# Two projections of the context moved from the attentions that use them to an earlier attention

## The chip, the cores and the metric

The kernel runs on one core of a Trainium2 chip, as one launch. The metric is device time in microseconds (us) of a whole execution. Three executions of the kernel before took 1496.79, 1498.08 and 1498.58 us: the median is 1498.08. The profiled execution is a fourth one.

## The reference

A decoder of two layers, batch 2, 512 tokens, width 256, with a context `ctx` of 2 x 1024 tokens. Six blocks, each added to its input behind a layer norm:

```python
x = x + yat_attention(layernorm(x))            # 16 heads of 16, keys from x
x = x + cross_attention(layernorm(x), ctx)     # 16 heads of 16, keys from ctx, biases
x = x + experts_top2(layernorm(x))             # 8 experts, 2 per token by a gate
x = x + window_attention(layernorm(x))         # 16 heads of 16, 128 tokens back
x = x + wide_cross_attention(layernorm(x), ctx)# 8 heads of 64, keys from ctx
x = x + experts_hash(layernorm(x))             # 8 experts, 2 per token by a hash
```

The first attention weighs a key by (1 + dot)^2 / (0.1 + 1 - dot) of normalised queries and keys, the others by a softmax. Both cross attentions project the same context: `k = ctx @ Wk + bk` and `v = ctx @ Wv + bv` with 256 columns, and `k = ctx @ Wk`, `v = ctx @ Wv` with 512 columns in the wide one. Neither depends on x.

## The kernel before, in words

Every block is a few stages, and a stage ends before the next begins. The tags in the tile names say which: `ya` is the first attention, `xa` the cross attention, `f` the top-2 experts, `wa` the window attention, `c` the wide attention, `g` the hash experts. Of each 16-head attention there are a norm (`yan`), a projection (`yap`), the attention proper (`yaa`) and an output (`yao`).

Products that need full precision are made of three: each operand is split into a high part (rounded to `fp32r`) and a low part (the rest), and TensorE multiplies high by high, low by high and high by low (`matmul3`, L94 to L96). Weights are split in the norm: ScalarE rounds (L286), VectorE subtracts (L264), after a wait for all weights that are to be split.

`stage_project` (L307) makes values (VectorE adds the bias, L425) and, in `yap`, normalises queries and keys (L448). Queries and keys then go in chunks of 512 columns through TensorE and are cut into three bf16 parts by VectorE, ScalarE (L398) and POOL (L486 and L491), which SyncE stores and loads again as stacks of rows.

`stage_attend` (L523) works in units of 128 by 1024 scores: 64 units in `yaa`, 128 in `xaa`, in eight groups of heads and batch. TensorE makes scores (L699), ScalarE and VectorE turn them into weights (in `yaa` Ln L762, Exp L765 and a multiplication on VectorE L832; in `xaa` Exp L755), and TensorE multiplies by the values (L726) some units later. In `xaa` and `waa` TensorE also has side tasks between a unit's pieces, above all the maxima of the next group (L677 and VectorE's L817); in `yaa` there are none. A group's sums are finished on VectorE in `yaa` (`sums_before`, `sums_after`) and on POOL in the others (L635 to L638). At the end of `yaa` SyncE writes the blanks (`blank_slots`, L1320): it fills the two scratch arrays into which the experts later sort tokens. `stage_out` (L879, products L890) makes eight output tiles after `yaa` (four after the others, whose first four are side tasks).

`stage_wide` (L953) works in eight pairs of heads of eight units each. `side_tasks` (L967) puts tasks of the coming pairs at the units: `q`, `k`, `v` (projections of the pair after next, or of the next two pairs' values), `max` (16 of the next pair, two or more per unit from unit 0 to 4), `rows` (the maxima laid into the queries as an extra row), `den` and `out`. All engines meet these tasks in the same order. ScalarE makes the high part and a shifted copy, the "twin", of queries and keys (L1154, L1160), VectorE the low part (L1199), the values' copy (L1203), the maxima (L1206) and the division by the sums (L1236 to L1238). POOL adds up the weights over units (L1043).

```python
out += [(kind, p + 2, c) for kind, c, at in (("q", 0, 4), ("k", 0, 5), ("k", 1, 6)) if i == at]
```

This line sets that queries are projected at unit 4 and keys at units 5 and 6.

## Time and profile before

| what | us |
|---|---|
| median of three executions | 1498.08 |
| profiled execution | 1496.66 |
| its span | 1494.9 |
| `yan`, `yap` | 0 to 25.9, to 75.1 |
| `yaa`, `yao` | 75.1 to about 232, to 249.2 |
| `xan`, `xap` | to 262.4, to 295 |
| `xaa` | to about 541 |
| norm of the wide attention, `cn` | 956.2 to 971 |
| wide attention, `c` | 971 to 1257 |

Over the span TensorE (PE) is busy 1186.4 us (79%), VectorE (DVE) 938.7 (63%), ScalarE (ACT) 720.2 (48%) and POOL 447.4 (30%). These shares are averages over stages that are limited by different engines, so a stage is to be read by its own windows. "PEclk" is the clock that TensorE was granted, as a share of its full 2.4 GHz: 0.50 is 1.2 GHz. Times in timelines are counted from the span's start.

### The profile page before, as it was taken

To read this page: it belongs to the slowest core of one execution; us is meant where nothing else is said; L and a number is where in the kernel's file an instruction comes from. 1 tells how busy PE (TensorE), PEld (TensorE's weight loads), DVE (VectorE), ACT (ScalarE), POOL (GpSimd) and SP (SyncE) were. 2 spreads that over 40 slices of the span, in tenths; PEclk is the share of its full clock that TensorE was granted. 3 is DMA by queue.
4 is the path that set the end of the run, shared out by engine and by line. 5 is a ranking of instruction groups with operands and counts; after the bars stand their busy time and mean duration, and the time that the engine had idled before them with its cause. 6 is when DMAs were issued, how large, how long until landed. Compare 5 with 4: busy or idle time off the path is not lost. (4 is left out here: it accounts for less than half of the span.)

```text
span 1494.9 us, 21396 instructions
## 1 busy us (share of the span) xinstructions
PE 1186.4 (79%) x7228; PEld 765.0 (51%) x7228; DVE 938.7 (63%) x1751; ACT 720.2 (48%) x990; POOL 447.4 (30%) x386
## 2 busy tenths in 40 slices
PE   5467775889999959788846499379999996199995
PEld 4300004712223239788846377355555543199995
DVE  6657775587887625476647575456777663455664
ACT  3299992426665734343312245344555342454551
POOL 2320000451121124412253424225555464520014
PEclk9666568969999987999977699779999998589998
DMA  4341701541210012433230630100000000542324
GB/s 129 105 106 47 157 0 35 179 75 33 63 33 1 2 32 86 135 109 99 71 131 29 169 74 15 57 1 1 1 1 1 1 1 3 166 142 96 114 89 145
DMA packets 94793, 102.21 MB, mean 68 GB/s; under 512 B 16097, under 2 KB 84594, under 8 KB 93922
## 3 DMA queue, kind: packets, MB, share of 16 engines
q1 hardware_dynamic: 85762, 81.93, 19.9%
q0 software_dynamic: 4752, 13.09, 2.5%
q10 hardware_dynamic: 4176, 5.82, 1.4%
q8 instruction: 64, 1.05, 0.3%
q14 instruction: 39, 0.32, 0.1%
HBM read 72.47 MB, written 28.21 MB: 67 GB/s over the span
## 5 line engine op out<-in xcount | busy, mean ns | idle before, releaser
L755 ACT ACTIVATE xaa_probs<-xaa_sc 128x1024 f32<-128x1024 f32 x128 | 127.5, 1022 | 101.0 <-PE xaa_sc L699 100.0
L817 DVE TENSOR_REDUCE xaa_mx<-xaa_side 128x1 f32<-128x512 f32 x256 | 157.8, 683 | 24.6 <-PE xaa_side L677 23.6
L1043 POOL TENSOR_TENSOR c_total<-c_total,c_probs 128x1024 f32<-128x1024 f32 x48 | 117.2, 2441 | 73.4 <-ACT c_probs L1172 72.2
L832 DVE SCALAR_TENSOR_TENSOR yaa_probs<-yaa_sc,yaa_lnb 128x1024 f32<-128x1024 f32 x64 | 78.0, 1224 | 55.0 <-ACT yaa_lnb L765 55.0
L1172 ACT ACTIVATE c_probs<-c_sc 128x1024 f32<-128x1024 f32 x64 | 65.6, 1024 | 95.5 <-PE c_sc L1101 95.1
L677 PE MATMUL xaa_side<-xa_kst,xa_qst 96*128 96x512 bf16 x256 | 101.3, 412 | 8.6 <-DVE xaa_mx L817 7.0
L699 PE MATMUL yaa_sc<-ya_qst,ya_kst 96*128 96x512 bf16 x128 | 59.1, 563 | 52.5 <-DVE yaa_probs L832 40.0
L1206 DVE TENSOR_REDUCE c_mx<-c_side 128x1 f32<-128x512 f32 x128 | 83.7, 687 | 22.1 <-PE c_side L1069 22.0
L699 PE MATMUL xaa_sc<-xa_qst,xa_kst 98*128 98x512 bf16 x256 | 91.6, 387 | 6.0 <-issue 4.0
L765 ACT ACTIVATE yaa_lnb<-yaa_lnb,yat_peak 128x1024 f32<-128x1024 f32 x64 | 73.5, 1148 | 2.1
L677 PEld LDWEIGHTS xaa_side<-xa_kst,xa_qst 96*128 96x128 bf16 x256 | 25.2, 99 | 94.4 <-DVE xaa_mx L817 82.0
L699 PEld LDWEIGHTS yaa_sc<-ya_qst,ya_kst 96*128 96x128 bf16 x128 | 8.5, 108 | 122.3 <-DVE yaa_probs L832 94.3
L762 ACT ACTIVATE yaa_lnb<-yaa_sc,yat_one 128x1024 f32<-128x1024 f32 x64 | 70.2, 1096 | 0.0
L1114 PE MATMUL c_acc<-c_probs,c_v 128*64 128x512 f32 x256 | 68.6, 616 | 0.2
L726 PE MATMUL xaa_acc<-xaa_probs,xa_vaug 128*32 128x512 f32 x512 | 68.0, 604 | 0.4 <-ACT xaa_probs L755 0.4
L1917 POOL TENSOR_TENSOR f_cell_l<-f_raw,f_cell_h 128x768 fp32r<-128x768 f32 x18 | 33.1, 1841 | 115.2 <-ACT f_cell_h L2096 115.2
L635 POOL TENSOR_TENSOR xaa_den<-xaa_den,xaa_rec 128x512 f32<-128x512 f32 x8 | 10.2, 1273 | 185.2 <-ACT xaa_rec L772 185.2
L1961 PE MATMUL f_up<-f_cell_h,f_xs_h 128*128 x184 | 54.6, 297 | 12.4 <-POOL f_cell_l L1917 12.4
L1069 PE MATMUL c_side<-c_k,c_q 128*128 128x512 f32 x128 | 55.0, 465 | 9.2 <-DVE c_k L1199 9.2
L2103 ACT ACTIVATE f_act_t<-f_up 128x256 f32<-128x256 f32 x64 | 24.0, 376 | 77.0 <-PE f_up L1963 76.9
L1651 ACT ACTIVATE g_h<-g_up 128x512 f32<-128x512 f32 x44 | 26.2, 595 | 72.4 <-PE g_up L1550 72.4
L1497 POOL DMA_INDIRECT g_back<-g_work,g_ids x22 | 21.2, 964 | 124.5 <-DVE g_work L1766 119.9
(568 smaller groups left out, 3658.1 us busy)
## 6 DMA issues: line engine op xcount, KB each, us to landing
g_raw<-in_L_ffn_W SPq DMA_DIRECT2D x64, 256.0 KB, 3.4
f_raw<-in_L_ffn_w_gate SPq DMA_DIRECT2D x32, 128.0 KB, 2.3
f_raw<-in_L_ffn_w_up SPq DMA_DIRECT2D x32, 128.0 KB, 2.4
f_raw<-in_L_ffn_w_down SPq DMA_DIRECT2D x32, 128.0 KB, 2.5
xa_k_parts<-xap_kc SPq DMA_DIRECT2D x4, 768.0 KB, 3.7
xn<-f_sorted ACTq DMA_DIRECT2D x23, 130.0 KB, 2.2
f_sorted<-blank SPq DMA_DIRECT2D x1, 2944.0 KB, 12.5
g_rows<-g_sorted POOLq DMA_DIRECT2D x22, 130.0 KB, 2.6
```

Of the source, the lines that this page charges most:

```text
L677: last = nc.tensor.matmul(ps[:, :], qst[0:ROWS, h, qt * P:(qt + 1) * P], kst[0:ROWS, h, half * 512:(half + 1) * 512], start=True, stop=True)
L699: last = nc.tensor.matmul(ps[:, half * 512:(half + 1) * 512], kst[0:rows, h, kt * P:(kt + 1) * P], qst[0:rows, h, :], start=True, stop=True)
L726: last = nc.tensor.matmul(out[VW * j:VW * (j + 1), :], m.vaug[:, b * kt_n + kt, 4 * g + j, :], probs[:, (4 * quad + j) % PR, i * 512:(i + ...
L755: nc.scalar.activation(probs[:, u % PR, 0:cols], sc[u % NS][:, 0:cols], ACT.Exp, scale=float(D) ** -0.5).then_inc(probs_ready, 1)
L762: nc.scalar.activation(lnb[:, u % 3, :], sc[u % NS][:, :], ACT.Ln, bias=R.yat_one[:, 0:1], scale=-1.0)\
L765: nc.scalar.activation(lnb[:, u % 3, :], lnb[:, u % 3, :], ACT.Exp, bias=R.yat_peak[:, 0:1], scale=-1.0).then_inc(rec_done, 1)
L817: ins = nc.vector.tensor_reduce(out=out[:, i // 2 % 4, i // 8, i % 2:i % 2 + 1], in_=ps[:, :], op=ALU.max, axis=AX.X)
L832: nc.vector.scalar_tensor_tensor(out=probs[:, u % PR, :], in0=sc[u % NS][:, :], scalar=3.0 + YAT_EPS, in1=lnb[:, u % 3, :], op0=ALU.add, o ...
L1043: nc.gpsimd.tensor_tensor(out, probs[:, (u - 1) % PR, :] if kt == 1 else out, probs[:, u % PR, :], ALU.add).then_inc(summed, 1)
L1114: last = nc.tensor.matmul(acc[D1 * j:D1 * (j + 1), :], v[:, p // 2 % 2, kt, at:at + D1], probs[:, u % PR, j * 512:(j + 1) * 512], start=kt ...
L1172: nc.scalar.activation(probs[:, u % PR, :], sc[u % 2][:, :], ACT.Exp, scale=float(D1) ** -0.5)\
L1206: last = nc.vector.tensor_reduce(out=mx[:, p % 2, i // 8, i // 2 % 4, i % 2:i % 2 + 1], in_=ps[:, :], op=ALU.max, axis=AX.X)
```

## The change

1. `yap` also loads the wide attention's key and value weights (SyncE, two of 512 KB) and the cross attention's key weights. ScalarE copies them behind its work on the norms, and POOL subtracts, ahead of its share of the chunks. The split wide weights lie in the place of the normalised x, which is no longer needed by then.
2. `yaa` gets 40 side tasks of 6 matmuls of 512 columns, one at two of three units from unit 2: eight for the cross attention's keys (cut into three bf16 parts by VectorE and POOL), sixteen for the wide keys, sixteen for the wide values. VectorE takes each out of its one bank ahead of the unit's weights, and SyncE writes it to memory. Four output tiles become side tasks too, at units 46, 49, 52 and 55. One bank for the output remains where there were two. All groups' last sums go to POOL.
3. `yao` makes four tiles in place of eight.
4. `xan` and `xap` have no key weights and no key projection; the stacks of keys are loaded from the scratch array.
5. The blanks are written in `xaa`, behind the fifth group's loads on SyncE's queue.
6. `cn` splits the query weights only, and SyncE first loads the wide keys and values of the first pairs.
7. In `c` there are no projections of keys and values. Queries are projected at unit 5 in place of 4; ScalarE and VectorE make the keys' parts from the loaded keys at units 6 and 7 in place of 5 and 6. The division is cut in two, at units 5 and 7, and the first output's tiles go from pair 4 to pair 5.

The core of the diff (lines that are only "..." mark what is left out):

```diff
-    chunks = [(b, w, k, c) for b in range(B) for w, n in (("q", 1), ("k", keys // 512)) for k in range(KE)
-              for c in range(n)]
+    chunks = [(b, w, k, 0) for b in range(B) for w in ("q" if cross else "qk") for k in range(KE)]
...
+                    act.wait_ge(later_in, 16 * (3 + KE))
+                    act.wait_ge(v_mm, n_v)
+                    nc.scalar.activation(R.xnT.hi[:, :, :], wide_full[:, :, :], ACT.Copy).then_inc(later_high, 1)
+                    for k in range(KE):
+                        nc.scalar.activation(m.wk_cross[:, k, :].hi.rearrange("p (d h) -> p d h", d=D),
+                                             cross_full[:, k, :].rearrange("p (h d) -> p d h", d=D), ACT.Copy)\
+                            .then_inc(later_high, 1)
...
+                if kind == "yat":
+                    pool.wait_ge(later_high, 1)
+                    nc.gpsimd.tensor_tensor(R.xnT.lo[:, :, :], wide_full[:, :, :], R.xnT.hi[:, :, :].bitcast(FP32),
+                                            ALU.subtract)
+                    for k in range(KE):
+                        pool.wait_ge(later_high, 2 + k)
+                        part = m.wk_cross[:, k, :]
+                        nc.gpsimd.tensor_tensor(part.lo.rearrange("p (d h) -> p d h", d=D),
+                                                cross_full[:, k, :].rearrange("p (h d) -> p d h", d=D),
+                                                part.hi.rearrange("p (d h) -> p d h", d=D).bitcast(FP32), ALU.subtract)
...
+                if kind == "yat":
+                    for i, n in enumerate(("Wk", "Wv")):
+                        sp.dma_start(wide_full[:, :, i * H1 * D1:(i + 1) * H1 * D1],
...
+                if cross:
+                    for gr in range(G):
+                        load_stacks(sp, m, gr, "k")
...
-    NS, NA = (3, 2) if yat else (2, 1)
+    NS, NA = (3, 1) if yat else (2, 1)
...
+        later_tasks = [("parts", b, k * CHUNKS + c) for b in range(B) for k in range(KE) for c in range(CHUNKS)] + [
+            ("keys", b, g * CHUNKS + c) for b in range(B) for g in range(G) for c in range(CHUNKS)] + [
+            ("values", b, kt) for b in range(B) for kt in range(CT)]
...
+            if yat:
+                first, last = G * UPG + 14, G * UPG + 14 + 3 * ST
+                return [task for n, task in enumerate(later_tasks) if u == 2 + 3 * n // 2] + [
+                    ("out", 0, t) for t in range(ST) if u == first + 3 * t]
...
-                if yat:
-                    blank_slots(sp, R)
+                    if kind == "cross" and gr == G:
+                        blank_slots(sp, R)
...
+                        share = (due if piece == 1 else 0) if yat else (due + (piece if window else 2 - piece)) // 3
...
+                        nc.vector.tensor_scalar(high, ps[:, :], bias, None, ALU.add).then_inc(later_step, 1)
+                        dve.wait_ge(later_step, n + 1)
+                        nc.vector.scalar_tensor_tensor(out=rest, in0=ps[:, :], scalar=bias, in1=high, op0=ALU.add,
+                                                       op1=ALU.subtract).then_inc(side_done, 1)
...
+                        nc.vector.tensor_copy(later[:, at % 4, :], ps[:, :]).then_inc(side_done, 1)
...
-                def sums_after(gr):
-                    a, d, r = accs[:, gr % 2, :], den[:, gr % 2, :], rec[:, gr % 2, :]
-                    dve.wait_ge(den_rec, gr + 1)
-
-                    link(nc.vector.tensor_tensor(d, d, r, ALU.mult))
-                    link(nc.vector.scalar_tensor_tensor(out=d, in0=d, scalar=-2.0, in1=r, op0=ALU.add, op1=ALU.mult))
-                    nc.vector.tensor_tensor(m.outT[gr // G][:, gr % G, :], a, d, ALU.mult).then_inc(divided, 1)
...
-        stage_out(nc, R, tag, m.outT, w_out, range(0 if kind == "yat" else ST, NT))
...
+        stage_out(nc, R, tag, m.outT, w_out, range(ST, NT))
...
-        if p // 2 + 1 < PAIRS // 2:
-            out += [("v", p // 2 + 1, 2 * (p % 2) + k) for k, at in enumerate((5, 7)) if i == at]
         if p + 2 < PAIRS:
-            out += [(kind, p + 2, c) for kind, c, at in (("q", 0, 4), ("k", 0, 5), ("k", 1, 6)) if i == at]
-        if p == HP and i >= 6:
+            out += [(kind, p + 2, c) for kind, c, at in (("q", 0, 5), ("k", 0, 6), ("k", 1, 7)) if i == at]
+        if p == HP + 1 and i >= 6:
             out += [("out", 0, 2 * (i - 6) + k) for k in range(2)]
         return out
-    before += [("v", 0, i) for i in range(2)] + [("rows", 0, 0)] + [("v", 0, i) for i in range(2, 4)]
+    before += [("rows", 0, 0)]
...
+                        pe.wait_ge(side_done, number["q", p, 0] + 1)
+                        pe.wait_ge(k_low, CQ * (p + 1))
...
+                            act.wait_ge(k_in[p % 2], 16 * (p // 2 + 1))
+                            full = kraw[:, p % 2, i * 512:(i + 1) * 512]
...
+                            last = nc.vector.tensor_tensor(k1[other, slot, at], kraw[own, p % 2, at],
+                                                           k1[own, slot, at].bitcast(FP32), ALU.subtract)
+                        last.then_inc(k_low, 1)
...
+                def scale(p):
+                    dve.wait_ge(refined, p + 1)
+                    nc.vector.scalar_tensor_tensor(out=outT[:, p % HP, :], in0=acc_s[:, :], scalar=-1.0, in1=den[p % 2],
                                                    op0=ALU.mult, op1=ALU.mult).then_inc(divided, 1)
...
-                    if i == 4 and p >= 1:
+                    if i == 5 and p >= 1:
+                    if i == 7 and p >= 1:
+                        scale(p - 1)
...
+            def early(sp):
+                for i in range(2):
+                    load_keys(sp, R, kraw, k_in, i)
+                for i in range(2):
+                    load_values(sp, R, v, v_in, i)
+            stage_norm(nc, R, "cn", loads, splits=[(wq_full[:, :, :], wq[:, :, :])],
+                       setup=lambda s: ({}, {"sync": early}), whole=1)
```

The order of instructions shows three places. First ScalarE in the wide attention, the first pair and the beginning of the next before the change; `c_probs` are a unit's weights, `c_q` and `c_k` queries and keys in their parts, `c_side` the bank that TensorE's side tasks fill:

```order
L1172 ACTIVATE c_probs<-c_sc 128x1024 x5
L1154 ACTIVATE c_q<-c_side 64x512 x2
L1160 ACTIVATE c_q<-c_q 64x512 x2
L1172 ACTIVATE c_probs<-c_sc 128x1024
L1154 ACTIVATE c_k<-c_side 64x512 x2
L1160 ACTIVATE c_k<-c_k 64x512 x2
L1172 ACTIVATE c_probs<-c_sc 128x1024
L1154 ACTIVATE c_k<-c_side 64x512 x2
L1160 ACTIVATE c_k<-c_k 64x512 x2
```

Here five units' weights stand ahead of the queries' copies, and the keys' parts come from the bank. After the change, the same place on ScalarE; `c_kraw` are the keys as loaded:

```order
L1294 ACTIVATE c_probs<-c_sc 128x1024 x6
L1276 ACTIVATE c_q<-c_side 64x512 x2
L1282 ACTIVATE c_q<-c_q 64x512 x2
L1294 ACTIVATE c_probs<-c_sc 128x1024
L1276 ACTIVATE c_k<-c_kraw 64x512 x2
L1282 ACTIVATE c_k<-c_k 64x512 x2
L1294 ACTIVATE c_probs<-c_sc 128x1024
L1276 ACTIVATE c_k<-c_kraw 64x512 x2
L1282 ACTIVATE c_k<-c_k 64x512 x2
```

All three pairs of copies stand one unit later, and the keys' copies read memory in place of a bank.

Second VectorE in the wide attention, from the last maxima of a pair to the first of the next but one, before (`c_mx` and `c_mxm` are maxima, `c_total` the sums, `c_acc_s` the output before the division):

```order
L1206 TENSOR_REDUCE c_mx<-c_side 128x1 x7
L1222 TENSOR_TENSOR c_mxm<-c_mx 128x8
L1199 TENSOR_TENSOR c_q<-c_side,c_q 64x512 x2
L1236 TENSOR_TENSOR c_total<-c_total 128x512
L1237 SCALAR_TENSOR_TENSOR c_total<-c_total 128x512
L1238 SCALAR_TENSOR_TENSOR xn<-c_acc_s,c_total 128x512
L1203 COPY c_v<-c_side 128x512
L1199 TENSOR_TENSOR c_k<-c_side,c_k 64x512 x2
L1212 TENSOR_SCALAR c_q<-c_side 1x512 x2
L1199 TENSOR_TENSOR c_k<-c_side,c_k 64x512 x2
L1203 COPY c_v<-c_side 128x512
L1206 TENSOR_REDUCE c_mx<-c_side 128x1 x6
```

The keys' low parts are apart here, between them the copies of the values. The same place on VectorE after the change:

```order
L1331 TENSOR_REDUCE c_mx<-c_side 128x1 x7
L1347 TENSOR_TENSOR c_mxm<-c_mx 128x8
L1328 TENSOR_TENSOR c_q<-c_side,c_q 64x512 x2
L1361 TENSOR_TENSOR c_total<-c_total 128x512
L1362 SCALAR_TENSOR_TENSOR c_total<-c_total 128x512
L1337 TENSOR_SCALAR c_q<-c_side 1x512 x2
L1316 TENSOR_TENSOR c_k<-c_kraw,c_k 64x512 x4
L1367 SCALAR_TENSOR_TENSOR xn<-c_acc_s,c_total 128x512
L1331 TENSOR_REDUCE c_mx<-c_side 128x1 x6
```

The copies of the values are gone, the four low parts of the keys stand together with `c_kraw` as an operand, and the division's last step stands behind them.

Third TensorE at the start of the first attention, before (`yaa_sc` are scores, `yaa_acc` outputs):

```order
L699 MATMUL yaa_sc<-ya_qst,ya_kst 128x512 x16
L726 MATMUL yaa_acc<-yaa_probs,ya_vaug 32x512 x4
L699 MATMUL yaa_sc<-ya_qst,ya_kst 128x512 x4
L726 MATMUL yaa_acc<-yaa_probs,ya_vaug 32x512 x4
L699 MATMUL yaa_sc<-ya_qst,ya_kst 128x512 x4
```

Nothing but scores and products stands here. The same place on TensorE after the change (`yaa_side` is the bank of the side tasks):

```order
L796 MATMUL yaa_sc<-ya_qst,ya_kst 128x512 x6
L94 MATMUL yaa_side<-ctxT_h,ya_wk_cross_h 128x512
L95 MATMUL yaa_side<-ctxT_l,ya_wk_cross_h 128x512
L96 MATMUL yaa_side<-ctxT_h,ya_wk_cross_l 128x512
L94 MATMUL yaa_side<-ctxT_h,ya_wk_cross_h 128x512
L95 MATMUL yaa_side<-ctxT_l,ya_wk_cross_h 128x512
L96 MATMUL yaa_side<-ctxT_h,ya_wk_cross_l 128x512
L796 MATMUL yaa_sc<-ya_qst,ya_kst 128x512 x2
L94 MATMUL yaa_side<-ctxT_h,ya_wk_cross_h 128x512
```

Side tasks stand between the scores from the third unit on, before the first product.

## Rows read from the trace of the kernel before

**Rows 1.** Windows, first attention: us, PE, PEld, DVE, ACT, POOL busy (count), clock, DMA share, GB/s.
```profile
75.06:223.30 148.24, 106.84 (x368) 14.32 (x368) 99.86 (x109) 145.96 (x142) 7.61 (x9) 0.62 0.34 78
```

**Rows 2.** Timeline, TensorE, first attention: start, busy us, engine, operation, idle before.
```profile
94.03 1.94 PE L726 MATMUL yaa_acc<-yaa_probs,ya_vaug 128*32 128x512 f32 x8
...
97.43 0.60 PE L699 MATMUL yaa_sc<-ya_qst,ya_kst 96*128 96x512 bf16 x2 [0.60 <-DVE yaa_probs L832]
97.96 1.07 PE L726 MATMUL yaa_acc<-yaa_probs,ya_vaug 128*32 128x512 f32 x8
```

**Rows 3.** Windows, projection of the cross attention.
```profile
262.40:295.00 32.60, 30.81 (x170) 26.94 (x171) 14.97 (x28) 16.63 (x25) 14.01 (x12) 0.93 0.55 182
```

**Rows 4.** Windows, a wide pair, and the pair with the first output.
```profile
1041.50:1072.00 30.50, 30.47 (x144) 17.44 (x142) 23.66 (x32) 16.80 (x22) 17.07 (x8) 1.00 0.01 1
1133.00:1174.30 41.30, 41.01 (x184) 24.27 (x182) 25.34 (x36) 16.79 (x22) 17.03 (x8) 1.00 0.00 1
```

**Rows 5.** Timeline, TensorE, output of the first attention.
```profile
241.38 7.07 PE L890 MATMUL yao_y<-ya_wo,ya_out 128*128 128x256 f32 x32
```

**Rows 6.** Timeline, TensorE, projection of the cross keys.
```profile
275.95 0.39 PE L95 MATMUL xap_feat<-ctxT_l,xa_wkh 128*128 128x512 f32 x1
276.18 0.39 PE L96 MATMUL xap_feat<-ctxT_h,xa_wkl 128*128 128x512 f32 x1
```

**Rows 7.** Timeline, ScalarE, norm of the wide attention.
```profile
963.70 1.06 ACT L286 ACTIVATE c_wqh<-c_wq 128x1024 fp32r<-128x1024 f32 x1 [0.22 <-DMA c_wv<-in_L_xattn_Wv]
```

**Rows 8.** Timeline, VectorE, first projection.
```profile
46.92 0.76 DVE L425 TENSOR_TENSOR ya_vaug<-yap_v,ya_bv 128x256 f32<-128x256 f32 x2 [0.68 <-PE yap_v L96]
...
49.70 0.58 DVE L448 TENSOR_TENSOR yap_qk<-yap_qk,yap_lns 128x256 f32<-128x256 f32 x1
```

**Rows 9.** The page's costliest groups, POOL: count, busy us, mean ns of one, idle before.
```profile
L1043 POOL TENSOR_TENSOR c_total<-c_total,c_probs 128x1024 f32<-128x1024 f32 x48 | 117.2, 2441 | 73.4 <-ACT c_probs L1172 72.2
```

**Rows 10.** Timeline, all engines, a wide pair.
```profile
1056.95 0.69 DVE L1237 SCALAR_TENSOR_TENSOR c_total<-c_total 128x512 f32<-128x512 f32 x1
...
1057.13 2.76 POOL L1043 TENSOR_TENSOR c_total<-c_total,c_probs 128x1024 f32<-128x1024 f32 x1 [3.46 <-ACT c_probs L1172]
...
1057.68 2.76 DVE L1238 SCALAR_TENSOR_TENSOR xn<-c_acc_s,c_total 128x512 f32<-128x512 f32 x1
```

**Rows 11.** The page: ScalarE's group of the cross attention, and a blank's transfer.
```profile
L755 ACT ACTIVATE xaa_probs<-xaa_sc 128x1024 f32<-128x1024 f32 x128 | 127.5, 1022 | 101.0 <-PE xaa_sc L699 100.0
...
f_sorted<-blank SPq DMA_DIRECT2D x1, 2944.0 KB, 12.5
```

**Rows 12.** Windows, one us of that norm's loads.
```profile
960.00:961.00 1.00, 0.00 (x0) 0.00 (x0) 0.51 (x4) 0.33 (x2) 0.00 (x0) 0.58 1.08 375
```

**Rows 13.** Timeline, TensorE, a wide pair: values, product, keys, scores, rows.
```profile
1023.70 0.28 PE L94 MATMUL c_side<-c_wvh,ctxT_h 128*128 128x256 f32 x1
...
1025.22 1.08 PE L1114 MATMUL c_acc<-c_probs,c_v 128*64 128x512 f32 x4
1026.23 0.50 PE L94 MATMUL c_side<-ctxT_h,c_wkh 128*128 128x512 f32 x1
...
1027.72 0.40 PE L1100 MATMUL c_sc<-c_q,c_k 128*128 128x512 f32 x1
...
1028.74 1.48 PE L1076 MATMUL c_side<-ident,c_mxm 128*1 128x128 f32 x16
```

**Rows 14.** Windows, start of the wide attention.
```profile
977.24:980.66 3.42, 0.00 (x0) 0.00 (x0) 1.76 (x3) 3.31 (x6) 3.15 (x5) 1.00 0.00 0
980.66:984.08 3.42, 2.31 (x5) 1.29 (x5) 2.50 (x5) 0.80 (x2) 1.24 (x2) 0.50 0.02 5
...
987.49:990.91 3.42, 3.42 (x17) 2.73 (x15) 1.08 (x2) 2.34 (x4) 0.00 (x0) 1.00 0.00 0
```

**Rows 15.** Timeline, ScalarE, a wide pair.
```profile
1022.99 1.20 ACT L1154 ACTIVATE c_q<-c_side 64x512 fp32r<-64x512 f32 x2 [2.26 <-PE c_side L96]
1024.22 1.27 ACT L1160 ACTIVATE c_q<-c_q 64x512 fp32r<-64x512 f32 x2
```

More of the change, by code:

```diff
@@ L209, in stage_norm @@
         to_split = s.sem("to_split")
-        n_split = min(3, len(loads)) if splits else 0
+        n_split = min(whole, len(loads)) if splits else 0
         scale_ready, normed_odd = s.sem("scale_ready"), s.sem("normed_odd")
@@ L322, in stage_project @@
         qc = s.sb("qc", [P, PARTS, B, KE, S], BF16)
-        kc = s.sb("kc", [P, PARTS, B, KE, keys], BF16)
+        kc = None if cross else s.sb("kc", [P, PARTS, B, KE, keys], BF16)
         rest = s.sb("rest", [P, 2, 512])
@@ L608, in _ @@
                         place(gr)
-                for gr in range(GR):
+                if yat:
+                    for u in range(units):
+                        if u >= UPG and u % UPG == 0 and u // UPG - 1 + G < GR:
+                            load(u // UPG - 1 + G)
+                        for task in side_tasks(u):
+                            put_away(sp, *task)
+                    for n in range(4):
+                        sp.wait_ge(later_out[n], 16 * ((len(later_tasks) - n_parts + 3 - n) // 4))
+                    for n in range(2):
+                        sp.wait_ge(parts_out[n], 16 * (n_parts // 2))
+                for gr in range(0 if yat else GR):
                     if not yat and not window and gr + AHEAD < GR:
@@ L863, in _ @@
                     if yat:
+                        for _ in side_tasks(u + 1):
+                            side(n)
+                            n += 1
                         weights(u)
-                        if u >= 2 and after(u - 2) is not None:
-                            sums_after(after(u - 2))
                         continue
@@ L1047, in _, with side @@
             def _(pe):
-                def side(n):
-                    kind, p, i = order[n]
+                def side(task):
+                    kind, p, i = task
+                    if kind == "k":
+                        return
+                    n = number[task]
                     ps = side_ps[n % 3]
@@ L1118, in _ @@
                 for n in range(len(before)):
-                    side(n)
+                    side(order[n])
                 n = len(before)
@@ L1137, in _, with side @@
                 copies = [0]
-                def side(n):
-                    kind, p, i = order[n]
+                def side(task):
+                    kind, p, i = task
+                    n = number.get(task)
                     if kind == "den":
```

258 lines of the change are left out of this document (172 added, 86 removed).

## The prediction

> **What bounds the kernel now.** I read the windows by stage first, then the timelines of the places that the diff touches, and the page for counts. No engine bounds the whole span, so each stage is priced by itself.
>
> In the first attention (75.06 to 223.30) ScalarE is busy 145.96 of 148.24 us [rows 1]: 64 units of 148.24/64 = 2.3 us. TensorE is busy 106.84, at a mean granted clock of 0.62. A unit's half product (4 matmuls) takes 1.94/2 us early, where the clock is low, and 1.07/2 later; a unit's scores 0.60 [rows 2]. So TensorE needs about 0.60 + 0.53 = 1.1 us of each 2.3 at the full clock and about 2.0 at the half one.
>
> The projection of the cross attention is bound by TensorE: 30.81 of 32.60 us [rows 3]. So is a wide pair (two heads, eight units): TensorE 30.47 of 30.50, VectorE 23.66, POOL 17.07, ScalarE 16.80. Six of the eight pairs prepare the next heads like this; the one that also writes the first output lasts 41.30 [rows 4]. They make 5 x 30.50 + 41.30 = 193.8 us.
>
> **The change part by part.** The sum is made against the profiled execution, 1496.66 us (span 1494.9 and 1.8 around it), which lies 1.4 below the median of 1498.08.
>
> *Work that goes from stages bound by TensorE.* Four of the eight output tiles after the first attention: the 32 matmuls of out1 took 7.07 us [rows 5], so -7.1. Cross keys: 8 chunks of 6 matmuls of 512 columns, which start 0.23 us apart [rows 6], so 48 x 0.23 = -11.0. One weight split of 512 columns stood ahead of the transposed x: half of the 1.06 us of 1024 columns [rows 7] on ScalarE and as much behind it on VectorE, so -1.1 at most and 0 at least; I take -1.0. Together -19.1.
>
> *Splits added in the first projection.* ScalarE now copies the wide weights (128x2048) once the value projections are done, and POOL subtracts them before it goes on to its share of the chunks. ScalarE splits 128x1024 in 1.06 us [rows 7], so 2.1 after 46.92, where the last values are being read [rows 8], gives 49.0. POOL handles 128x1024 in 2441 ns [rows 9], so 4.9, until 53.9. VectorE's normalisation of queries and keys starts at 49.70 [rows 8] and has both inputs in SBUF. Whether it can run beside POOL is the first dispute: in the wide stage VectorE's L1238 with two SBUF inputs took 2.76 us, where its neighbour L1237 took 0.69, and it ended within 0.6 us of POOL's add [rows 10]. If POOL holds it off, it waits 53.9 - 49.7 = 4.2, and two POOL operations on 128x256 (a quarter of 2.44 each) add 1.3: +5.5. If not, the chunks wait for VectorE anyway: 0. I take +5.5, since [rows 10] is the nearest.
>
> *Side work in the first attention.* Forty tasks of 6 matmuls in 64 units: 6 x 0.23 x 40/64 = 0.86 us a unit. At the full clock TensorE then has 0.60 + 0.53 + 0.86 = 2.0 of 2.3 us, hidden behind ScalarE; at the half one about 3.6, not hidden. Low end 0. The product of 1.94 us shows the half clock at the start [rows 2]; for three units there (3.6 - 2.3) x 3 = 3.9, less what the score buffers lend: +3.5. The four output tiles put twelve units at some 2.6 us of TensorE; score buffers absorb most of 12 x 0.3: +1. Together +4.5; the high end is rival two. VectorE gets one or two evacuations from PSUM per task (0.76 for two 128x256 pieces [rows 8]) before a unit's weights: 99.86 of 148.24 was busy, so there is room. At the end POOL does the last sums in place of VectorE: four operations on 128x512, some half of 2.44 us each [rows 9], against three of 0.69 [rows 10], which gives +2.8 at most; one has a single input and may be quicker: +2.5 (low end 0).
>
> *Blanks.* They go from the end of the first attention to the cross attention, ahead of the seventh group's rows on the same SyncE queue. One transfer takes 12.5 us, two 25; a group of 16 units takes (127.5 + 101.0)/8 = 28.6 us of ScalarE's time [rows 11]. They fit: 0, at worst +2 if something else uses the queue.
>
> *Norm ahead of the wide stage.* The first keys and values (two of 512 KB, two of 1 MB) go on SyncE's queue ahead of wq. Before, the first split waited for three weights of 512 KB until 963.70 [rows 7]; now 2.1 MB more lie ahead, at 375 GB/s [rows 12] 5.6 us. Two of three splits of 1.06 go. +3.5, at least 0 and at most +5.6.
>
> *Start of the wide stage.* Four value tasks go, 1.52 us each [rows 13], -6.1. The two first pairs' key projections lay beside ScalarE's copies: ScalarE was busy 3.31 of 3.42 us from 977.24, TensorE 0. After that idle stretch TensorE ran at 0.50 until 987.49 [rows 14]. The stretch of 6.8 us at half clock now falls on the first rows and scores (1.48 + 4 x 1.02 [rows 13] at the full clock), which gives some 5 back: -1 (bounds -6 to 0).
>
> *Six wide pairs.* TensorE loses two key chunks of 1.49 and two value tasks of 1.52 per pair [rows 13]: 30.5 - 6.0 = 24.5 us. But what the next pair's maxima wait for doesn't go. They need both key chunks in their two forms, and ScalarE makes them in order: queries, scores' Exp, keys, Exp, keys. Queries take 1.20 + 1.27 [rows 15], keys the same, so 3 x 2.5 + 2 x 1.05 = 9.7 us from the end of the query projection. The change has also put them one unit later. Meanwhile TensorE has two scores (2 x 1.02), the rows 1.48, two products (2 x 1.01) [rows 13] and about 0.5 of scores: 6.0. So it idles 3.7 per boundary. The keys' low part now reads two SBUF operands, and lies beside POOL's add, which runs 17.07 of 30.5 us [rows 4]: with the wait of [rows 10] it comes 1.8 later (half of 2.44, and what it keeps the next instruction from). Idle 5.5. After an idle stretch of 3.42 us the clock was 0.50 for 6.8 us [rows 14]; that slows maxima which VectorE paces otherwise, 2.3 more. Five boundaries of 7.8 = 39.0 (the sixth is covered by the outputs, which now stand in pair 5). New: 6 x 24.5 + 10.8 (41.3 - 30.5) + 39.0 = 196.8, so +3.0. Without the port wait -6.0; without the fall of the clock -8.5; with neither -17.5, where VectorE (23.66) comes next.
>
> The Trainium skill bears on the dispute ("SBUF — State Buffer", "Who interferes with whom"): a VectorE instruction with two SBUF inputs and a GpSimd instruction that reads SBUF share a port pair, and whichever has it keeps the other out for its whole duration. The 2.76 us of L1238 agrees; no row of before shows the normalisation or the keys' low part beside POOL. By the rule the sum is the one below, without it 14.5 less.
>
> **Sum.** -19.1 + 5.5 + 4.5 + 2.5 + 0 + 3.5 - 1 + 3.0 = -1.1: 1495.6 in the profiled execution, 1497.0 by the median.
>
> **Rivals.**
> 1. The port wait does not reach the path: POOL's subtract starts after the normalisation, or the keys' low part falls between two adds. For it: POOL is idle 44% of a pair, and one quick VectorE operation (L1237, 0.69) started only 0.2 us before an add [rows 10]. Against it: L1238's 2.76. -5.5 - 5 x 1.8 = -14.5: 1482.5.
> 2. Slower: the first attention turns to TensorE's pace for long. The mechanism: the half clock, at which a unit costs 3.6 in place of 2.3. For it: the mean of 0.62 over the stretch [rows 1], so the half clock holds in most of it now. Against it: more work leaves TensorE idle less, and where it was busy 3.42 of 3.42 us the clock was 1.00 [rows 14]. It decides from three more units on (3 x 1.3 = 3.9, past 1501). A sixth of the 64 units gives 10.7 x 1.3 = +14: 1511; a third +28: 1525.
> 3. The bubbles of the wide pairs don't pull the clock down: -5 x 2.3 = -11.5: 1485.5. For it: TensorE is busy 80% of a pair even so; against it: [rows 14].
>
> That the change doesn't do what it says can be left out: the order shows the moved matmuls.
>
> **How the numbers follow.** What a measurement of this kernel can tell from no change is about 0.2%, here 1495.1 to 1501.1. The forecast gets 0.45, with its own range of 6 us to each side (1491 to 1503, from the bounds of the projection's wait and of the norm): faster 0.14, same 0.19, slower 0.12. Rival 1 gets 0.20 and rival 3 0.10, nearly all faster. Rival 2 gets 0.25, nearly all slower, less what rivals 1 and 3 may give back beside it. Faster 0.45, same 0.20, slower 0.35. The range reaches from rival 1 to the sixth of rival 2: 1481 to 1512; further out lie both rivals 1 and 3 together, and the third of rival 2.
>
> **What would show it.** VectorE's first normalisation in the first projection starting or ending near 53.9 (port wait), or at 49.7 (rival 1). The first attention's length against 148.2: 152 to 154 by the forecast, 162 or more by rival 2, with TensorE's mean clock in it. A wide pair of 32 us with a hole of some 5 us before its first maximum and a clock below 1.00 behind it; a pair of 28 without the hole's cost. The cross projection shorter by 11, the first attention's outputs by 7, the split in the wide norm 5 to 6 us later. I am wrong if the pairs fall to 25 us, or if the first attention's units grow past 2.5 us.

## The result, and the profile after

The changed kernel took 1508.25 us (median of 8, 1502.31 to 1513.52) against 1497.99 before (median of 8): a ratio of 1.0073, interval 1.0051 to 1.0095. It is slower by some 10 us, where 1497.0 was forecast. The profiled execution's span is 1505.9 us, 11.0 longer than before.

The stages end one after another, so the difference can be split by where each stage's first instruction stands in the two traces. The terms of the sum, as forecast and as they came:

| term | forecast | measured |
|---|---|---|
| first projection (splits of the wide weights) | +5.5 | +5.7 |
| first attention, first Ln to last Ln | +4.5 | +17.3 |
| first attention, last Ln to first output product | +2.5 | +3.5 |
| first attention's output stage | -7.1 | -7.3 |
| norm of the cross attention | -1.0 | -1.1 |
| projection of the cross attention | -11.0 | -7.1 |
| cross attention (blanks) to the wide norm | 0 | +1.0 |
| norm of the wide attention | +3.5 | -2.6 |
| start of the wide attention, to its first scores | -1 | -2.9 |
| wide attention from there to the last experts | +3.0 | +5.2 |
| last experts, and the rest | 0 | -0.7 |
| sum | -1.1 | +11.0 |

One term carries the miss: the first attention. Two smaller ones, of opposite sign, cancel in part: the cross projection came 3.9 worse and the wide norm 6.1 better than forecast.

Of the 17.3 us, 1.2 belong neither to the tasks nor to the tiles. In the changed kernel ScalarE makes the reciprocals of a group's sums one unit earlier. Those of the seventh group stood behind the last unit's work and now stand ahead of its Ln; the list of changes and the forecast leave this out. ScalarE before, and then after:

```profile
220.99 1.10 ACT L762 ACTIVATE yaa_lnb<-yaa_sc,yat_one 128x1024 f32<-128x1024 f32 x1
...
223.18 0.61 ACT L770 ACTIVATE yaa_rec<-yaa_den 128x512 f32<-128x512 f32 x1
```

```profile
242.52 0.61 ACT L868 ACTIVATE yaa_rec<-yaa_den 128x512 f32<-128x512 f32 x1
...
243.70 1.10 ACT L860 ACTIVATE yaa_lnb<-yaa_sc,yat_one 128x1024 f32<-128x1024 f32 x1
```

All experiments have this step too. Where it would mislead, losses below are given up to unit 62, the last but one (they count from 0); there the changed kernel has lost 16.1 us.

The windows of the changed kernel show the first attention from its first to its last scores, the cross projection, and a wide pair (columns as in [rows 1]):

```profile
80.70:240.60 159.90, 134.27 (x624) 65.66 (x624) 116.25 (x138) 143.88 (x138) 48.63 (x49) 0.96 0.36 107
280.40:305.60 25.20, 19.91 (x121) 18.03 (x122) 8.96 (x20) 7.46 (x10) 4.68 (x4) 0.84 0.94 206
1044.40:1077.40 33.00, 27.92 (x106) 13.46 (x106) 21.07 (x30) 16.93 (x22) 17.25 (x7) 0.86 0.05 16
```

In the first attention TensorE is busier than in [rows 1] and its mean clock is 0.96 in place of 0.62: the half clock of rival 2 is gone from most of it. Yet ScalarE is no longer busy throughout. Its groups in that stretch say what it waits for (count, busy, mean ns, idle before, and who ended it):

```profile
L863 ACT ACTIVATE yaa_lnb<-yaa_lnb,yat_peak 128x1024 f32<-128x1024 f32 x62 | 71.3, 1150 | 2.0
L860 ACT ACTIVATE yaa_lnb<-yaa_sc,yat_one 128x1024 f32<-128x1024 f32 x63 | 69.5, 1103 | 12.4 <-PE yaa_sc L796 12.3
```

It waits 12.3 us for scores. Why is to be read in the timeline of the tasks for the cross attention's keys (start, busy us, engine, line); from 100 to 120 us the granted clock is 1.00:

```profile
101.11 0.59 PE L796 MATMUL yaa_sc<-ya_qst,ya_kst 96*128 96x512 bf16 x2 [1.41 <-DVE yaa_probs L947]
...
102.92 0.61 PE L796 MATMUL yaa_sc<-ya_qst,ya_kst 96*128 96x512 bf16 x2
...
104.71 0.50 PE L94 MATMUL yaa_side<-ctxT_h,ya_wk_cross_h 128*128 128x512 f32 x1 [1.18 <-DVE yaa_later_rest L897]
...
107.30 0.60 PE L796 MATMUL yaa_sc<-ya_qst,ya_kst 96*128 96x512 bf16 x2
...
103.12 0.75 DVE L895 TENSOR_SCALAR yaa_later_k<-yaa_side,ya_bk_cross 128x512 bf16<-128x512 f32 x1 [1.02 <-PE yaa_side L96]
103.90 0.75 DVE L897 SCALAR_TENSOR_TENSOR yaa_later_rest<-yaa_side,ya_bk_cross,yaa_later_k 128x512 f32<-128x512 f32 x1
...
101.74 1.12 ACT L860 ACTIVATE yaa_lnb<-yaa_sc,yat_one 128x1024 f32<-128x1024 f32 x1 [0.70 <-PE yaa_sc L796]
...
107.94 1.11 ACT L860 ACTIVATE yaa_lnb<-yaa_sc,yat_one 128x1024 f32<-128x1024 f32 x1 [1.71 <-PE yaa_sc L796]
```

VectorE takes the side product out of its one bank in two operations, 0.75 us each. TensorE, whose next side task needs that bank, stands idle for 1.18 us, and the next scores stand behind that task on its queue; ScalarE gets them 1.71 us late. There is a second way: VectorE's multiplication (L947), which sets a score buffer free, stands behind the two operations too. At 101.11 TensorE has waited 1.41 us for it, and ScalarE gets those scores 0.70 us late. Of what ScalarE waits in units 7 to 14, 2.7 us stand behind a wait for the bank and 1.6 behind a wait for the multiplication. ScalarE has no reserve here (145.96 of 148.24 in [rows 1]), so what it loses is lost.

Unit by unit against before, the loss comes in two stretches. The first four units lose 0.0 us, although the clock is still 0.50 from 80.7 to 84 us. By unit 16, just past these eight tasks (units 2 to 12), 6.0 us are lost; 2.4 of them come by unit 8, around a second fall of the clock (0.66 from 92 to 96 us), the other 3.6 at a clock of 1.00. From there to unit 44, where only wide tasks stand, it is 1.6, with a third fall of the clock (0.50 from 160 to 162 us). From there to unit 62, where the four output tiles are mixed in, it is 8.4. TensorE's and ScalarE's lines at the third and the last tile:

```profile
211.71 1.89 PE L751 MATMUL yaa_side<-ya_wo,xn 128*128 128x256 f32 x8
...
220.96 3.68 PE L751 MATMUL yaa_side<-ya_wo,xn 128*128 128x256 f32 x8 [1.81 <-DVE yaa_later L904]
...
226.21 1.12 ACT L860 ACTIVATE yaa_lnb<-yaa_sc,yat_one 128x1024 f32<-128x1024 f32 x1 [2.40 <-PE yaa_sc L796]
```

The third tile takes 1.89 us of TensorE, in a unit of 2.3 that already holds 1.1. At the last one TensorE first waits 1.81 us for the bank, the clock falls to 0.53 for its 3.68 us, and ScalarE waits 2.40 us for the scores behind it. Four of the runs below (`e3` to `e6`) have the same first attention; there units 16 to 44 lost 0.6 us, this tile took 1.99 us, units 44 to 62 lost 6.2 to 6.3, and the 64 units 14.0 to 15.5. So the 17.3 of this execution is the upper end of five.

The last sum, on POOL:

```profile
253.38 1.26 POOL L711 TENSOR_TENSOR yaa_den<-yaa_den,yaa_rec 128x512 f32<-128x512 f32 x1 [4.75 <-ACT yaa_rec L870]
254.72 0.62 POOL L713 TENSOR_SCALAR yaa_den<-yaa_den 128x512 f32<-128x512 f32 x1
255.43 1.26 POOL L716 TENSOR_TENSOR yaa_den<-yaa_den,yaa_rec 128x512 f32<-128x512 f32 x1
256.77 1.26 POOL L717 TENSOR_TENSOR ya_out<-yaa_accs,yaa_den 128x512 f32<-128x512 f32 x1
```

POOL's four operations last 4.65 us, where VectorE's three lasted 2.14 (229.84 to 231.98 in the trace of before): the +2.5 of the forecast. Most of the rest of the +3.5 is the last products, 2.66 us in place of 1.92.

The projection of the cross attention lost four of its eleven microseconds at its end: SyncE's queue, ScalarE's queue and the first product of the attention:

```profile
280.35 5.46 SPq L546 DMA_DIRECT2D xa_kst<-xa_k_parts  x12
288.37 5.30 SPq L533 DMA_DIRECT2D xa_q_parts<-xap_qc  x4
...
301.64 1.26 ACTq L546 DMA_DIRECT2D xa_qst<-xa_q_parts  x3
...
305.56 2.00 PE L774 MATMUL xaa_side<-xa_kst,xa_qst 96*128 96x512 bf16 x4 [5.29 <-DMA xa_qst<-xa_q_parts]
```

Twelve loads of key stacks (3.1 MB) were issued ahead of the queries' four stores. ScalarE could load the first query stack only at 301.64, 11 us after its own last work on the queries (290.70).

In the wide norm, SyncE issues the query weights first and the early keys behind them (the list of changes has the keys first):

```profile
968.02 0.40 SPq L227 DMA_DIRECT2D c_wq<-in_L_xattn_Wq  x1
...
969.38 0.82 SPq L1394 DMA_DIRECT2D c_kraw<-c_keys  x2
...
975.17 1.04 ACT L286 ACTIVATE c_wqh<-c_wq 128x1024 fp32r<-128x1024 f32 x1
```

The split (L286) waits for no transfer: no idle time stands ahead of it, in place of the 0.22 us in [rows 7].

A boundary of two wide pairs in the timeline: TensorE, VectorE, POOL:

```profile
1077.56 0.77 PE L1185 MATMUL c_side<-c_k,c_q 128*128 128x512 f32 x1 [4.99 <-DVE c_k L1316]
...
1074.74 2.56 DVE L1316 TENSOR_TENSOR c_k<-c_kraw,c_k 64x512 fp32r<-64x512 f32 x2 [0.90 <-ACT c_k L1276]
...
1073.49 2.56 POOL L1162 TENSOR_TENSOR c_total<-c_total,c_probs 128x1024 f32<-128x1024 f32 x1 [0.90 <-ACT c_probs L1294]
```

and two windows there (the clock is the last number but two):

```profile
1072.80:1076.10 3.30, 0.00 (x0) 0.00 (x0) 2.38 (x3) 3.13 (x5) 2.56 (x1) 0.74 0.00 0
1076.10:1079.40 3.30, 1.84 (x4) 1.16 (x4) 2.57 (x4) 0.19 (x1) 0.00 (x0) 0.50 0.00 0
```

A hole of 4.99 us in TensorE, ended by the keys' low part, which took 2.56 us beside POOL's add, and a clock of 0.50 behind it. This is the picture that was forecast (a hole of 5.5 us, a pair of 32): pairs take 33.1, 32.1, 33.0 and 33.2 us in place of 30.5.

### The profile page after: what moved, and what is told of

It is laid out like the page before. It is cut to its first block and busy times, and to the rows that moved or that the text cites. A ratio compares the mean times of both kernels' runs of the same rounds, so it can differ in the third digit from the quotient of the medians.

```text
span 1505.9 us, 21431 instructions
## 1 busy us (share of the span) xinstructions
PE 1168.3 (78%) x7132; PEld 764.2 (51%) x7132; DVE 934.6 (62%) x1747; ACT 712.5 (47%) x973; POOL 495.3 (33%) x429
## 3 DMA queue, kind: packets, MB, share of 16 engines
q8 instruction: 64, 1.05, 0.3%
## 5 line engine op out<-in xcount | busy, mean ns | idle before, releaser
L1185 PE MATMUL c_side<-c_k,c_q 128*128 128x512 f32 x128 | 59.6, 502 | 39.0 <-DVE c_k L1316 31.7
L947 DVE SCALAR_TENSOR_TENSOR yaa_probs<-yaa_sc,yaa_lnb 128x1024 f32<-128x1024 f32 x64 | 76.7, 1217 | 17.9 <-ACT yaa_lnb L863 13.7
L860 ACT ACTIVATE yaa_lnb<-yaa_sc,yat_one 128x1024 f32<-128x1024 f32 x64 | 70.6, 1103 | 12.4 <-PE yaa_sc L796 12.3
L1230 PE MATMUL c_acc<-c_probs,c_v 128*64 128x512 f32 x256 | 72.8, 651 | 0.2
L2071 POOL TENSOR_TENSOR f_cell_l<-f_raw,f_cell_h 128x768 fp32r<-128x768 f32 x18 | 33.2, 1842 | 115.3 <-ACT f_cell_h L2250 115.3
L1185 PEld LDWEIGHTS c_side<-c_k,c_q 128*128 128x128 f32 x128 | 26.9, 219 | 79.9 <-issue 40.8
L1651 POOL DMA_INDIRECT g_back<-g_work,g_ids x22 | 21.3, 967 | 125.8 <-DVE g_work L1920 121.2
L796 PE MATMUL yaa_sc<-ya_qst,ya_kst 96*128 96x512 bf16 x128 | 40.5, 403 | 26.6 <-DVE yaa_probs L947 14.7
```

Of the source, the lines that this page charges most:

```text
L796: last = nc.tensor.matmul(ps[:, half * 512:(half + 1) * 512], kst[0:rows, h, kt * P:(kt + 1) * P], qst[0:rows, h, :], start=True, stop=True)
L860: nc.scalar.activation(lnb[:, u % 3, :], sc[u % NS][:, :], ACT.Ln, bias=R.yat_one[:, 0:1], scale=-1.0)\
L947: nc.vector.scalar_tensor_tensor(out=probs[:, u % PR, :], in0=sc[u % NS][:, :], scalar=3.0 + YAT_EPS, in1=lnb[:, u % 3, :], op0=ALU.add, o ...
L1185: last = nc.tensor.matmul(ps[:, :], q1[:, slot, qt * P:(qt + 1) * P], k1[:, slot, c * 512:(c + 1) * 512], start=True, stop=True)
L1230: last = nc.tensor.matmul(acc[D1 * j:D1 * (j + 1), :], v[:, p // 2 % 2, kt, at:at + D1], probs[:, u % PR, j * 512:(j + 1) * 512], start=kt ...
```

## The experiments

All are the changed kernel with the edit shown. Those with one execution are read by their stages, since one execution's whole time says little here (1502 to 1514 for the same kernel); stages without an edit differ by up to some 3 us between them, and the longest, from the cross attention to the wide norm, by 5.

**The output tiles back in the output stage** (`e1`).

```diff
-                return [...] + [("out", 0, t) for t in range(ST) if u == first + 3 * t]
+                return [task for n, task in enumerate(later_tasks) if u == 2 + 3 * n // 2]
...
-        stage_out(nc, R, tag, m.outT, w_out, range(ST, NT))
+        stage_out(nc, R, tag, m.outT, w_out, range(0 if kind == "yat" else ST, NT))
```

Expected: 

> The four output tiles of the first attention go back from its units 46 to 55 to the output stage; nothing else differs from the changed kernel. There the 64 units took 161.9 us from the first Ln to the last against 144.6 before, and 9.6 of the 17.3 us were lost from unit 44 on. Theory (the output tiles block the one bank, TensorE and VectorE's weights in their units): the loss from unit 44 on falls to 1 to 2 us, the 64 units to about 154, the output stage grows back by 7.3; the span falls by about 1. Rival (the end of the stretch is slow whatever stands in it, because TensorE has side work with little left to hide it): the loss stays at 8 or more and the span grows by about 7.

Measured: the 64 units lose 9.7 us in place of 17.3, 2.0 of it from unit 44 on, of which 1.2 are the reciprocals. The output stage takes 16.5 in place of 9.6. The span is 1506.7, not 1 us shorter but 0.8 longer, which one execution does not tell from nothing. The theory of the tiles holds: without them units 44 to 62 lose 0.8 us in place of 8.4 here and 6.2 to 6.3 in `e3` to `e6`. So the tiles cost 5.4 to 7.6 us in the attention, about the 6.9 that they save behind it.

**The tasks for the cross attention's keys at the end** (`e2`), with the output tiles back.

```diff
-        later_tasks = [("parts", ...) ...] + [("keys", ...) ...] + [("values", ...) ...]
+        later_tasks = [("keys", ...) ...] + [("values", ...) ...] + part_tasks
```

Expected: 

> As the run with the output tiles back, and the eight tasks for the cross attention's keys stand behind the 32 wide ones (units 50 to 60 in place of 2 to 12). In the changed kernel units 0 to 16 lost 6.0 us. Theory (these tasks cost VectorE two operations each, one waiting for the other, ahead of a unit's weights): units 0 to 16 lose at most 1.5 us, and units 48 to 62 lose 4 to 6. Rival (the start is slow by itself: half clock, buffers that fill): units 0 to 16 still lose 5 to 6, units 48 to 62 at most 2.

Measured: units 0 to 16 lose 0.04 us, units 0 to 52 together 0.1, and from there to unit 62 it is 4.1, at a clock of 1.00 (the reciprocals and the last unit add 1.3). The loss moves with the eight tasks; the 32 wide tasks cost nothing, although TensorE does the same six matmuls for them. The start of the stretch is not slow by itself.

**Loads and the subtract in other places** (`e3`).

```diff
                 if cross:
-                    for gr in range(G):
-                        load_stacks(sp, m, gr, "k")
+                    load_stacks(sp, m, 0, "k")
...
-                    load_stacks(sp, m, gr, "q" if kind == "cross" else "qk")
+                    load_stacks(sp, m, gr)
```

and POOL's block for the wide weights moved behind its loop over the chunks.

Expected: 

> Two edits in two stages. In the cross attention's projection SyncE loads the key stacks of the first group only, and the other three at the start of the attention as before. Theory (12 loads of key stacks stand ahead of the queries' stores on one queue): from the first projection product to the first side product of the attention 25.2 us become about 21.3 (3.9 less). Rival (the stores and loads of queries take that long by themselves): 25 stay. In the first projection POOL subtracts the wide weights behind its chunks. Theory (POOL's subtract keeps VectorE's normalisation out): from the first projection product to the first scores 54.8 us become about 49.3. Rival (the subtract only moves to the stage's end): 54 or more stay.

Measured: the cross projection takes 20.0 us in place of 25.2. ScalarE's query load and TensorE's first product, after SyncE's three loads and four stores:

```profile
274.66 1.28 SPq L545 DMA_DIRECT2D xa_kst<-xa_k_parts  x3
281.77 4.51 SPq L532 DMA_DIRECT2D xa_q_parts<-xap_qc  x4
...
285.71 1.26 ACTq L545 DMA_DIRECT2D xa_qst<-xa_q_parts  x3
...
294.71 0.81 PE L773 MATMUL xaa_side<-xa_kst,xa_qst 96*128 96x512 bf16 x3 [1.11 <-PEq L345]
```

The query stack is asked for 11.0 us after the stage's first product in place of 21.3, and the attention starts without a wait for it. The first projection takes 51.0 us in place of 54.8. VectorE's normalisation (its first operation alone, then all up to 62 us) and POOL's subtract in the changed kernel, and then in this one:

```profile
50.71 4.22 DVE L457 TENSOR_TENSOR yap_qk<-yap_qk,yap_lns 128x256 f32<-128x256 f32 x1
...
50.71 11.67 DVE L457 TENSOR_TENSOR yap_qk<-yap_qk,yap_lns 128x256 f32<-128x256 f32 x14
...
49.98 4.50 POOL L500 TENSOR_TENSOR xnT_l<-yap_wide_full,xnT_h 128x2048 fp32r<-128x2048 f32 x1 [6.97 <-ACT xnT_h L399]
54.43 2.12 POOL L505 TENSOR_TENSOR ya_wk_cross_l<-yap_cross_full,ya_wk_cross_h 128x256 fp32r<-128x256 f32 x2
```

```profile
50.40 7.98 DVE L457 TENSOR_TENSOR yap_qk<-yap_qk,yap_lns 128x256 f32<-128x256 f32 x16
...
70.02 4.49 POOL L504 TENSOR_TENSOR xnT_l<-yap_wide_full,xnT_h 128x2048 fp32r<-128x2048 f32 x1
74.47 1.65 POOL L509 TENSOR_TENSOR ya_wk_cross_l<-yap_cross_full,ya_wk_cross_h 128x256 fp32r<-128x256 f32 x2
```

Alone, sixteen normalisations take 7.98 us; beside POOL fourteen took 11.67. The first one took 4.22 us and ended at 54.9, just behind POOL's subtract (54.5): the sign that the forecast named. Of 5.7 us 3.8 come back and not all, since the subtract now ends the stage at 76.1. One part of the rival is thus right too.

**Queries and keys one unit earlier** (`e4`).

```diff
-            out += [... for kind, c, at in (("q", 0, 5), ("k", 0, 6), ("k", 1, 7)) if i == at]
+            out += [... for kind, c, at in (("q", 0, 4), ("k", 0, 5), ("k", 1, 6)) if i == at]
```

Expected: 

> In the wide attention queries and keys are made at units 4, 5 and 6, as before the change, in place of 5, 6 and 7. In the changed kernel a pair lasts 33.0 us with a hole of 5.0 us in TensorE ahead of the first maximum. Theory (the hole is the chain from the query projection to the keys' low part, less what TensorE has meanwhile): one more unit of scores and product, 2 us, stands in it; the hole falls to about 3, the pair to about 30 to 31, five pairs give 10 to 15. Rival (the hole is VectorE's wait for POOL's add): the low parts take 2.0 to 2.6 us as now and the pairs stay at 32 to 33.

Measured: the pairs grow to 34.2 us. The theory fails here, and the rival comes nearer, though it had 32 to 33: the low parts still take 2.35 us. The hole ahead of the first maximum falls to 1.4 us, but another opens ahead of the scores. VectorE's division and TensorE:

```profile
1068.09 2.72 DVE L1362 SCALAR_TENSOR_TENSOR c_total<-c_total 128x512 f32<-128x512 f32 x1
...
1072.27 0.79 PE L1216 MATMUL c_sc<-c_q,c_k 128*128 128x512 f32 x1 [4.60 <-DVE c_q L1337]
```

Now the division falls beside an add of POOL (1067.36 to 1070.26) and takes 2.72 us where it took 0.69 (1069.68); the added row of the queries, L1337, stands behind it, and TensorE waits 4.60 us for that.

**POOL's add cut to eight columns** (`e6`), so most of the sums of the wide attention are left out (from a pair's second addition on).

```diff
-                    nc.gpsimd.tensor_tensor(out, ..., probs[:, u % PR, :], ALU.add).then_inc(summed, 1)
+                    nc.gpsimd.tensor_tensor(out[:, few], ..., probs[:, u % PR, few], ALU.add).then_inc(summed, 1)
```

Expected: 

> Leaves out most of the wide attention's sums: from the second addition of a pair on POOL adds 8 columns in place of 1024; the order of everything is that of the changed kernel. It prices VectorE's wait for POOL. Theory: the keys' low parts (2.03 and 2.56 us for two) take 1.39 again, the hole of 5.0 us falls by the 1.2 of the last one to 3.8, and the clock still falls: the pair 33.0 becomes about 31 to 32. Rival (the wait costs more, since it also keeps the divisions and the added rows back): 29 or less. Second rival (it costs nothing on the path): 33.

Measured: pairs of 30.8 us. TensorE's wait at a boundary, and the low part:

```profile
1076.77 0.62 PE L1186 MATMUL c_side<-c_k,c_q 128*128 128x512 f32 x1 [3.81 <-DVE c_k L1317]
...
1075.13 1.39 DVE L1317 TENSOR_TENSOR c_k<-c_kraw,c_k 64x512 fp32r<-64x512 f32 x2 [1.54 <-ACT c_k L1277]
```

The hole is 3.81 us (forecast without the port wait: 3.7), the low part 1.39. VectorE's wait beside POOL's add, the port wait of the forecast, is worth 1.2 us of the hole and some 2 of a pair.

**Keys at units 2 and 3** (`e5`), queries at unit 5 as in the changed kernel.

```diff
-            out += [... for kind, c, at in (("q", 0, 5), ("k", 0, 6), ("k", 1, 7)) if i == at]
+            out += [... for kind, c, at in (("q", 0, 5), ("k", 0, 2), ("k", 1, 3)) if i == at]
```

Expected: 

> In the wide attention the keys' parts are made at units 2 and 3, the queries at unit 5 as in the changed kernel; the keys are loaded a pair ahead, so ScalarE need not make them behind the queries. Theory (the chain queries, Exp, keys, Exp, keys on ScalarE makes the hole): 5 to 6 of the 9.7 us of the chain go from behind the query projection, the hole falls from 5.0 us to under 1, TensorE's clock stays at 1.00, a pair lasts 25 to 28 us in place of 33. Rival (VectorE's waits for POOL's add make the hole, wherever the keys stand): low parts and divisions still take 2 us and more a piece, VectorE becomes the bound, and the pairs stay at 30 or above.

Measured: pairs of 26.7 us; from the first scores to the last experts 248.8 us in place of 272.8 (before: 267.6). A pair's window:

```profile
1066.40:1093.10 26.70, 25.27 (x108) 12.19 (x107) 21.34 (x31) 16.86 (x23) 17.35 (x8) 1.00 0.25 79
```

TensorE is busy 25.27 of 26.70 us at full clock, where its work was forecast to fall to 24.5. The rival falls: the first two low parts still take 2.22 us, but off the path, and no hole of more than 1.2 us is left at the boundaries that follow. The hole came from the keys' place behind the queries in the order of ScalarE and VectorE, not from the keys as such.

**The tasks spread** (`e7`): one task for the cross attention's keys among four wide ones, output tiles back, the last sum on VectorE.

```diff
+        later_tasks = [t for n, part in enumerate(part_tasks) for t in wide_tasks[4 * n:4 * n + 2] + [part] +
+                       wide_tasks[4 * n + 2:4 * n + 4]]
...
-                for gr in range(GR):
+                for gr in range(GR - 1 if yat else GR):
```

Expected: 

> In the first attention the eight tasks for the cross attention's keys stand one among four wide tasks, over units 5 to 57, the output tiles are made in the output stage, and the last group's sum is finished on VectorE. Theory (two operations of VectorE per task cost only where such tasks follow each other; wide tasks cost nothing): the 64 units lose 0 to 1 us against before (17.3 in the changed kernel, 5.5 with the tasks together at the end), and from the last Ln to the first output product 14.9 us become about 12.4. Rival (each such task costs its 0.7 us wherever it stands): the units lose 5 to 6.

Measured: the 64 units lose 7.2 us, 6.1 of it by unit 62, so the rival holds: a task costs 0.5 (`e2`) to 0.9 us (`e1`) wherever it stands, here 0.8 at a clock of 1.00. From the last Ln to the first output product it takes 12.6 us in place of 14.9, as expected. At one task:

```profile
130.16 0.50 PE L94 MATMUL yaa_side<-ctxT_h,xnT_h 128*128 128x512 f32 x1 [1.18 <-DVE yaa_later_rest L899]
...
133.39 1.11 ACT L861 ACTIVATE yaa_lnb<-yaa_sc,yat_one 128x1024 f32<-128x1024 f32 x1 [0.80 <-PE yaa_sc L797]
```

The bank's 1.18 us again, and 0.80 of it reach ScalarE.

**Together** (`e8`): the edits of `e3`, `e5` and `e7`, and one operation of VectorE per task (the last, shown against `e7`).

```diff
-                        nc.vector.tensor_scalar(high, ps[:, :], bias, None, ALU.add).then_inc(later_step, 1)
-                        dve.wait_ge(later_step, at + 1)
-                        nc.vector.scalar_tensor_tensor(out=rest, in0=ps[:, :], scalar=bias, in1=high, ...)
+                        nc.vector.tensor_scalar(rest, ps[:, :], bias, None, ALU.add).then_inc(side_done, 1)
...
+                    nc.gpsimd.tensor_copy(out[:, 2, :], rest).then_inc(later_mid, 1)
+                    nc.gpsimd.tensor_tensor(rest, rest, out[:, 2, :], ALU.subtract).then_inc(later_mid, 1)
```

Expected: 

> Six edits of the changed kernel together, in stages of their own: the wide keys at units 2 and 3; the three later groups' key stacks loaded in the attention; POOL's subtract of the wide weights behind its chunks; the output tiles in the output stage; the last group's sum on VectorE; and the tasks for the cross attention's keys spread one in five, where VectorE now takes each out in one operation and POOL makes all three bf16 parts. Theory (a task costs the first attention what VectorE does for it beyond one copy): the 64 units lose 1 us or less against before (7.2 with two operations), and the whole sums up to 1508 - 29 (keys) - 5 (loads) - 4 (subtract) - 10 to 12 (units and last sum, the output stage 8 longer taken off) = 1456 to 1466. Rival (TensorE's work for the tasks itself costs about 0.8 us each for these eight): the units lose 5 to 7, the whole comes to 1462 to 1472.

Measured: 1466.35 us (median of 5, 1463.98 to 1471.30) against 1498.50 (median of 9): a ratio of 0.9798, interval 0.9775 to 0.9821. It beats both kernels. The whole lies just above the theory's 1456 to 1466 and inside the rival's 1462 to 1472, so the units decide, and they are the theory's: they lose 0.17 us by unit 62, where `e7` lost 6.1, and 1.4 in all with the reciprocals. ScalarE's group of Ln in the first attention (count, busy, mean ns, idle before):

```profile
L864 ACT ACTIVATE yaa_lnb<-yaa_sc,yat_one 128x1024 f32<-128x1024 f32 x64 | 70.2, 1097 | 0.0
```

VectorE's one operation in the timeline:

```profile
87.75 0.74 DVE L900 TENSOR_SCALAR yaa_later_rest<-yaa_side,ya_bk_cross 128x512 f32<-128x512 f32 x1
```

and the window from the first to the last scores:

```profile
76.50:220.00 143.50, 122.33 (x592) 57.02 (x592) 110.19 (x126) 141.28 (x137) 62.88 (x65) 0.99 0.39 120
```

ScalarE waits 0.0 us for scores, with all forty tasks of TensorE in place. TensorE's work for them was not the price; VectorE's second operation was: in the first attention it is what sets this run apart from `e7` (POOL does two more operations per task).

## Why the prediction was wrong

The step that failed is the side work in the first attention, +4.5 in the sum and +17.3 measured (14.0 to 17.3 in five executions of it). It was priced by throughput: TensorE's 2.0 us of each 2.3 at full clock "hidden behind ScalarE", half clock for three units, and +1 for four tiles whose excess the score buffers would absorb. VectorE was passed with "there is room", from its busy time. What the runs showed is a latency: a task's second operation on VectorE holds the one bank, and with it TensorE's next task and the scores behind that, and it holds back the multiplication that frees a score buffer (`e2`, `e7`, `e8`: 4.2 to 6.1 us for eight tasks by unit 62, 0.2 with one operation). The tiles cost 5.4 to 7.6 in the attention (`e1`), not 1: more than the whole 12 x 0.3 that the buffers were to absorb. The reciprocals' 1.2 were not in the sum. The half clock of the first units, which made up +3.5 of the +4.5, cost nothing by itself: `e2` and `e7` have it too (0.50 up to 84 us) and lose 0.01 us by unit 8.

Rival 2 had the right place and nearly the right time (1511), but by luck: its mechanism holds for the smaller part at most. More work raised TensorE's mean clock from 0.62 to 0.96, and in `e2` and `e7` units were late at a clock of 1.00. Behind the start the half clock came back three times in the profiled execution (around 93, 161 and 222 us), and `e3` to `e6` lose 1.8 to 3.3 us less in all.

Right, with their sizes: the port wait in the first projection (+5.7 for +5.5; `e3` shows that it is POOL's place), the output stage, the cross norm, the last sum's +2.5 on POOL (with the products ahead of it +3.5). Right in the mechanism: the wide pairs (hole 4.99 for 5.5, fall of the clock), with +5.2 for +3.0; a part is TensorE's work, 25.3 us a pair (`e5`) for 24.5. `e6` splits the hole as forecast (3.81 for 3.7). So rival 1 and rival 3 fall: the port wait reaches the path at both places, and the clock does fall.

Off in size: the cross projection (-7.1 for -11.0). The matmuls went, but the twelve key loads were never followed onto SyncE's queue, where the queries' stores came behind them (`e3`: 5.2 us back). Off in sign: the wide norm (-2.6 for +3.5). The step had the keys' loads ahead of the query weights; they are issued behind, so only the two splits counted. This error of 6.1 hid as much of the miss, by luck. (The sum of ScalarE's chain in a pair, 3 x 2.5 + 2 x 1.05, is 9.6 and not 9.7.)

What stays open: how much of a task's cost comes by the bank and how much by the multiplication, since one operation less shortens both and no run had a second bank. Open too is what the fall of the clock alone costs in a pair. `e6` leaves 30.8 us; with 25.3 of TensorE's work and 3.8 of hole, 1.7 remain, against the 2.3 taken for the clock, but no run had the hole without the fall.

## What to carry to other kernels

Work put into gaps of an engine that is not the bound is free only if every hand-over is: follow the side result's bank from the engine that fills it to the one that empties it, and count what stands behind the wait on both queues. Where the bounding engine has no reserve, price the latency of that ring, not busy shares. A load that is issued early is ahead of every later store on its queue; here that cost 5.2 us (`e3`).
